# Where the weight products of a cross-attention and butterfly-FFN kernel stand among its last three attention steps

**Profile.** How to read it: one execution, slowest core, us unless ns; L and a number is a source line. 1 busy time by engine, 2 the same in 40 slices (tenths; PEclk the granted TensorE clock), 3 DMA queues, 4 the chain that set the end, 5 groups by cost and what they waited for, 6 DMA issues and landing times. The chain is left out here.

```text
span 541.5 us, 11115 instructions
## 1 busy us (share of the span) xinstructions
PE 468.1 (86%) x4202; PEld 393.0 (73%) x4202; DVE 321.7 (59%) x655; ACT 290.8 (54%) x534; POOL 179.7 (33%) x314
## 2 busy tenths in 40 slices
PE   0845848998998989999888679799999999999996
PEld 0633636786876858787675367589999899999985
DVE  5974838377685785867838745454453535545442
ACT  2551326567576666666538636356455455555451
POOL 4332524836558366423406700110220303113010
PEclk9976979699898998999899879899999999999999
DMA  8979999975969859489794000001010100101011
GB/s 288 295 197 190 283 178 319 177 221 158 171 211 191 217 157 187 169 169 239 215 189 100 5 1 2 0 2 39 0 39 0 39 5 33 39 0 39 1 39 40
DMA packets 30943, 65.56 MB, mean 121 GB/s; under 512 B 5186, under 2 KB 22338, under 8 KB 27458
## 3 DMA queue, kind: packets, MB, share of 16 engines
q1 hardware_dynamic: 30900, 64.97, 46.9%
HBM read 47.00 MB, written 17.56 MB: 119 GB/s over the span
## 5 line engine op out<-in xcount | busy, mean ns | idle before, releaser
L834 DVE TENSOR_REDUCE neg_max<-psum 128x4 f32<-128x512 f32 x128 | 81.9, 682 | 39.6 <-PE psum L1029 39.1
L1341 PEld LDWEIGHTS psum<-attend_mem,attend_mem 128*128 128x128 f32 x768 | 98.0, 191 | 3.3
L1341 PE MATMUL psum<-attend_mem,attend_mem 128*128 128x256 f32 x768 | 100.2, 283 | 0.0
L1295 DVE TENSOR_TENSOR attend_mem<-odd_stack_mem,attend_mem 128x512 fp32r<-128x512 f32 x64 | 48.5, 758 | 83.1 <-ACT attend_mem L1281 83.1
L1329 PE MATMUL psum<-project_mem,value_mem 128*128 128x512 f32 x384 | 96.2, 392 | 1.4 <-PEq L470 1.4
L1280 ACT ACTIVATE odd_stack_mem<-psum,hid_bias 128x512 f32<-128x512 f32 x64 | 44.2, 690 | 86.9 <-PE psum L1329 85.4
L1329 PEld LDWEIGHTS psum<-project_mem,value_mem 128*128 128x128 f32 x384 | 69.1, 189 | 13.7 <-issue 1.6
L685 ACT ACTIVATE exps_mem<-psum 128x512 f32<-128x512 f32 x128 | 68.7, 592 | 18.6 <-PE psum L1029 18.5
L1261 POOL TENSOR_TENSOR odd_stack_mem<-x_all,bias_sum 128x1024 f32<-128x1024 f32 x8 | 19.2, 2396 | 155.3 <-DMA out_x<-odd_stack_mem 134.5
L1029 PE MATMUL psum<-attend_mem,attend_mem 102*128 102x128 bf16 (+1 forms) x512 | 44.7, 226 | 15.3 <-issue 7.8
L617 POOL TENSOR_TENSOR project_mem<-project_mem,project_mem 128x512 bf16<-128x512 f32 x32 | 37.5, 1183 | 47.2 <-ACT project_mem L725 47.2
(11 more groups left out here) (105 smaller groups left out, 766.5 us busy)
## 6 DMA issues: line engine op xcount, KB each, us to landing
part_scr<-project_mem SPq DMA_DIRECT2D x32, 384.0 KB, 4.5
attend_mem<-part_scr SPq DMA_DIRECT2D x16, 384.0 KB
odd_stack_mem<-part_scr SPq DMA_DIRECT2D x16, 384.0 KB
x_all<-in_x SPq DMA_DIRECT2D x8, 512.0 KB, 3.6
project_mem<-in_ctx_t SPq DMA_DIRECT2D x8, 512.0 KB, 6.3
value_mem<-in_masks SPq DMA_DIRECT2D x8, 512.0 KB, 6.7
attend_mem<-part_scr SPq DMA_DIRECT2D x16, 256.0 KB
odd_stack_mem<-part_scr SPq DMA_DIRECT2D x16, 256.0 KB
```

Source lines behind the costliest of these rows:

```text
L834: nc.vector.tensor_reduce(neg_max[:, n, b, 4 * q:4 * q + 4], SLOT[slot][:, q, :].rearrange("p (h n) -> p h n", n=P), AX_X, ALU.max, negate ...
L1295: nc.vector.tensor_tensor(gl[:, buf], gf[:, buf], gh[:, buf].bitcast(F32), ALU.subtract)\
L1341: last = nc.tensor.matmul(Y[b // 2][:, (b % 2) * DM:(b % 2 + 1) * DM], t[:, c % HID_BUFS, tok], w[:, c, :], start=(c == 0 and i == 0 and b ...
```

**Old kernel.**

| what | value |
|---|---|
| median of three runs | 537.36 us (537.09 to 542.79) |
| the profiled execution | 543.24 us, span 541.5 us |
| TensorE busy | 468.1 us (86%) |
| VectorE, ScalarE, GpSimd busy | 321.7, 290.8, 179.7 us |
| mean granted TensorE clock | 0.938 |
| step 6, first to last score (timeline) | from about 248 us |
| step 7 (timeline) | from 283.84 us |
| step 8 (timeline) | from 316.95 us |
| output projection of step 8 (timeline) | from 344.08 us, then the FFN |

**Task.**

```python
x = x + xattn(layernorm(x), ctx, ctx)          # e / (1 + sum(e)), e = exp(scores - max)
h = layernorm(x) @ W_exp + b_exp               # 256 -> 1024
h = butterfly(h, up_weights)                   # 10 stages of 2x2 mixes, strides 1 to 512
h = gelu(h + up_bias)                          # exact gelu
h = butterfly(h, down_weights)                 # 10 stages
x = x + h @ W_con + b_con + down_bias          # 1024 -> 256
```

**Modification.** Five things move; each product, mix and score is still computed once.

- Step 7 keeps eight of the twelve up mixes, two in slot 0 and then one a slot; the last four go into slots 0 to 3 of step 8. VectorE and GpSimd alternate as owners (before, GpSimd had every third).
- In step 8 the order of the five products turns: first the transposed blocks and the two down products, then the two transposed up weights, in slots 0, 1, 3, 5, 7. The growing of the down blocks moves from slot 0 of step 8 to the end of step 7; the low part of the last product moves behind the slots of step 8, after the split of the attention output.
- The first scores of step 8 and the last transposed maxima are issued in step 7, ahead of its output projection.
- The split attention output of step 7 stands in the context tiles `ch`, `cl` and not in `ah`, `al`, which share memory with the exponentials.
- In step 6, block products alternate with the value products and with the two halves of the output projection.

```diff
-        PRODUCT_TURNS = (0, 1, 3, 4, 6)
+        PRODUCT_TURNS = (0, 1, 3, 5, 7)
+        BLOCKS_TURNED, DOWN_MADE, UP_TURNED = 0, (1, 2), (3, 4)
...
-        UP_MIX_TURNS = (1, 3, 4, 6, 7, 9, 10, 12)
+        UP_MIX_TURNS = {"up mixes": (2, 3, 4, 5, 6, 7, 8, 8, 8), "products": (9, 10, 11, 12, 12, 12, 12, 12, 12)}
...
-            return "pool" if butterfly == "down mixes" or n % 3 == 2 else "dve"
+            return "pool" if butterfly == "down mixes" or n % 2 else "dve"
...
+        def attn_parts(butterfly):
+
+            return (ch, cl) if butterfly == "up mixes" else (ah, al)
...
-                        if butterfly == "products" and i == 0:
+                        if butterfly == "products" and i == 5:
                             mixed(dve, "up mixes", 2 * N_PAIR, N_PAIR - 1)
                             nc.vector.tensor_tensor(hid_bias[:], pre[:, :, DM], upb[:], ALU.add).then_inc(bias_ready, 1)
-                        if butterfly == "products" and i == 0:
-                            for k in range(1, BLOCK_STAGES):
-                                grow_blocks(1, k)
-                        if butterfly == "products" and i - 1 in PRODUCT_TURNS and i != 4:
+                        if butterfly == "products" and i - 1 in PRODUCT_TURNS[1:]:
                             split_product_low(PRODUCT_TURNS.index(i - 1))
...
+                    if butterfly == "up mixes":
+                        for k in range(1, BLOCK_STAGES):
+                            grow_blocks(1, k)
                     if butterfly == "products":
 
+                        split_product_low(UP_TURNED[1])
                         split_ffn_tokens(dve, 0)
...
-                    if n == 0:
+                    if n == BLOCKS_TURNED:
                         pe.wait_ge(bank_free[1][1], use(1, "output", g))
+                        pe.wait_ge(grow, 2 * (BLOCK_STAGES - 1))
+                    elif n == DOWN_MADE[0]:
+                        pe.wait_ge(made_high, 1)
+                    else:
+                        pe.wait_ge(made_free, n - 1)
+                    if n == UP_TURNED[0]:
                         mixed(pe, "up mixes", 2 * N_PAIR, N_PAIR - 1)
...
-                        if attend and i < 2 * GB:
+                        if attend and i < 2 * GB and not (butterfly == "products" and i == 0):
...
+                        if butterfly == "up blocks" and i == 2 * GB + 1:
+                            exp_blocks(attend, 0)
                         if attend and half == 1 and n >= 1:
                             turn_heads(attend, n - 1)
-                        if attend and i == 0:
+                        if attend and i == 0 and butterfly != "products":
                             turn_max(attend, GB - 1)
...
-                        if butterfly == "up blocks" and i > 2 * GB:
-                            exp_blocks(attend, i - 2 * GB - 1)
-                        if value and i == 2 * GB:
-                            tokens_product("value", value, 0, ch, cl, 2)
-                        if value and i == 2 * GB + 1:
-                            tokens_product("value", value, 1, ch, cl, 2)
+                        if butterfly == "up blocks" and i == 2 * GB + 2:
+                            exp_blocks(attend, 1)
+                        late = butterfly == "up blocks"
+                        for c in range(2):
+                            if value and i == 2 * GB + c + late:
+                                tokens_product("value", value, c, ch, cl, 2)
...
+                    if butterfly == "up mixes":
+                        pe.wait_ge(max_in[0], 32 * G)
+                        score_half(0, use(0, "exp", maxima), maxima.start % 2, 0, SCORE_ROWS_M, True, with_masks)
+                        turn_max(maxima, GB - 1)
                     if attend:
                         if butterfly == "products":
                             pe.wait_ge(made_free, 4)
                         for c in range(2):
                             pe.wait_ge(pair_free[c], at(pair_table, "attn", attend) + 1)
                         for c in range(2):
-                            tokens_product("output", attend, c, ah, al, 3)
-                    if butterfly == "up blocks":
-                        exp_blocks(attend, 3)
+                            tokens_product("output", attend, c, *attn_parts(butterfly), 3)
+                            if butterfly == "up blocks" and c == 0:
+                                exp_blocks(attend, 3)
```

More of the change, by code:

```diff
@@ L400, in pairs_until @@
                 return N_PAIR // 4 * (maxima.n - 1) + (DOWN_MIX_TURNS[i] if i >= 0 else 0)
-            return UP_MIX_TURNS[i] if i >= 0 else 0
+            return UP_MIX_TURNS[butterfly][i] if i >= 0 else 8 if butterfly == "products" else 0
         def mix_pairs(butterfly, maxima, i):
-            if butterfly not in ("down mixes", "up mixes"):
+            if butterfly not in ("down mixes", "up mixes", "products"):
                 return []
@@ L449, in build @@
         flat = "p a b -> p (a b)"
-        made_pieces = [(w1h[:, k, :], w1l[:, k, :]) for k in range(KD)]
-        made_pieces += [(blocks[1 - last_block].rearrange(flat), None)]
+        made_pieces = [(blocks[1 - last_block].rearrange(flat), None)]
         made_pieces += [tuple(w[:, c:c + HC // 2, :].rearrange(flat) for w in (w2h, w2l)) for c in (0, HC // 2)]
+        made_pieces += [(w1h[:, k, :], w1l[:, k, :]) for k in range(KD)]
+        def attn_parts(butterfly):
+            return (ch, cl) if butterfly == "up mixes" else (ah, al)
         def use(s, name, g):
@@ L789, in step @@
                         take_rows(maxima, 2)
+                    if butterfly == "up blocks":
+                        take_blocks(0)
                     if value:
@@ L793, in step @@
                         take_values(value, 0)
-                    if butterfly == "up blocks":
-                        take_blocks(0)
-                    if value:
+                    if value and butterfly != "up blocks":
                         take_values(value, 1)
-                    if butterfly == "up blocks":
-                        take_blocks(1)
                     if attend:
@@ L802, in step @@
                             act.wait_ge(pair_full[c], at(pair_table, "attn", attend) + 1)
-                            nc.scalar.activation(ah[:, c, :], PAIR_BANK[c], ACT.Copy).then_inc(a_high, 1)
+                            nc.scalar.activation(attn_parts(butterfly)[0][:, c, :], PAIR_BANK[c], ACT.Copy).then_inc(a_high, 1)
                     if butterfly == "products":
@@ L811, in step @@
                     if butterfly == "up blocks":
+                        take_blocks(1)
+                        take_values(value, 1)
                         take_blocks(2)
@@ L967, in step @@
                         normalise(attend, GB - 1)
+                        high, low = attn_parts(butterfly)
                         for c in range(2):
                             dve.wait_ge(a_high, 2 * attend.n + c + 1)
-                            nc.vector.tensor_tensor(al[:, c, :], PAIR_BANK[c], ah[:, c, :].bitcast(F32),
+                            nc.vector.tensor_tensor(low[:, c, :], PAIR_BANK[c], high[:, c, :].bitcast(F32),
                                                     ALU.subtract).then_inc(pair_free[c], 1)
+                    if butterfly == "up mixes":
+                        for k in range(1, BLOCK_STAGES):
+                            grow_blocks(1, k)
                     if butterfly == "products":
+                        split_product_low(UP_TURNED[1])
                         split_ffn_tokens(dve, 0)
@@ L1133, in make_product @@
                 def make_product(g, n):
-                    if n == 0:
+                    if n == BLOCKS_TURNED:
                         pe.wait_ge(bank_free[1][1], use(1, "output", g))
-                        mixed(pe, "up mixes", 2 * N_PAIR, N_PAIR - 1)
[L1138 to L1143, removed]
+                        pe.wait_ge(grow, 2 * (BLOCK_STAGES - 1))
[4 more added lines that the diff above has]
+                    if n == UP_TURNED[0]:
+                        mixed(pe, "up mixes", 2 * N_PAIR, N_PAIR - 1)
                     for q in range(2):
-                        for j in range(4 if n < 3 else 2):
-                            if n < 2:
+                        for j in range(2 if n in DOWN_MADE else 4):
+                            if n in UP_TURNED:
+                                k = n - UP_TURNED[0]
                                 last = nc.tensor.transpose(SLOT[1][:, q, j * P:(j + 1) * P],
-                                                           pre[:, 4 * q + j, n * P:(n + 1) * P], ident[:, :])
-                            elif n == 2:
+                                                           pre[:, 4 * q + j, k * P:(k + 1) * P], ident[:, :])
+                            elif n == BLOCKS_TURNED:
                                 last = nc.tensor.transpose(SLOT[1][:, q, j * P:(j + 1) * P],
```

(2 more changed lines are left out.)

**Effect.** Change in run time: -0.73%.

The changed kernel takes 535.73 us (median of 20 runs, 531.88 to 538.07), the kernel before 539.15 us (20 runs, 535.66 to 542.84). The ratio is 0.9927 with a 95% interval of 0.9907 to 0.9946: 0.73% faster, about 3.9 us (the medians differ by 3.4 us), a little over half of the 6.8 us forecast. A run that lies over 1.5% above the fastest of its kernel is called slow and left out of the ratios; there was one, the profiled run of the third row in the table of experiments, 537.30 us where the other three took 529.13 to 533.13 us.

The account below looks back on a forecast made before the run. The prediction took the hand-over between engines from 271 to 347 us as the limit, with the FFN keeping TensorE filled. 3 + 2 + 2 + 1 - 1.2, about 6.8 us of 537.4, gave 530.6 us, between 526.5 and 536.0 us.

Parts of the forecast that it names:

- Step 8, forecast minus 2 us: In step 8 the 2.23 us wait for a low part goes, as the second product waits for the high part alone.
- Step 7, forecast 3 us: In step 7 fewer factors and pairs let GpSimd's idle 1.13 us shrink: 0.8 us in each of four turns, 3 us.
- End of step 7, forecast 2 us: Before step 7's output projection, early scores fill about 1 us of TensorE's idle 1.46 us; the clock might give 1 us more.
- a clock that holds: At step 7's end a granted clock that holds might give 1 us, since block growth would then hold back the residual.
- Step 6, forecast 1 us: The block products of step 6 lose two small waits, 1 us.
- Tail, forecast plus 1.2 us for the last low part: The last low part, 1.21 us, stands between attention split and last projection, which already waits 1.61 us: plus 1.2 us.
- The way to a slower end: Near 540 us if GpSimd's pairs delay step 7's maxima and the last low part lowers the clock into the FFN; slower 0.07.

Follow-up runs that it names:

- third row in the table of experiments: The changed kernel with the last product's low part of step 8 made before VectorE's last normalisation and the attention split; 531.88 us, 0.9855 of the kernel before.

**Why the prediction was right in direction and wrong in size.**

The direction was right: faster, and 535.73 us is inside the range of 526.5 to 536.0 us, just below its top. The size was wrong: 6.8 us forecast, 3.9 us measured, so it came out as "within 1%", which had a chance of 0.33, and not as "faster by over 1%" with 0.60. The main cause is step 8. The change makes steps 6 and 7 shorter by 6.5 us (2.8 us by the order in step 6 and 3.7 us by the mixes, each read from a profile with that part undone). But the way from the start of step 7's output projection to the FFN became 2.4 us longer, 40.8 us against 38.4 us in the two profiles, where the forecast had it shorter. Two low parts on VectorE do that. With both moved forward in VectorE's program this way took 36.6 us, and the kernel 0.9854 of the time before (0.9820 to 0.9888), where the change as made took 0.9927 (0.9907 to 0.9946). So about 3.9 us, as much as the change brought, were lost to where these two stand.

- **Step 8, forecast minus 2 us: the step that failed.** The prediction said the 2.23 us wait of a product for a low part goes, since the second product now waits for the high part alone. It does go. But the third product, the second down product, still waits for a low part, and the prediction did not look at what now stands ahead of that in VectorE's program. The four mixes that moved were counted as gone from step 7 and put at nothing in step 8. There a mix that waits for ScalarE's factors held VectorE for 6.82 us, the low part that could have run at 310.69 us ran at 313.78 us, and TensorE waited 1.61 us. With only the low parts put ahead of the mixes that wait was gone, and the second down product took 1.99 us and not 3.78 us. The way from the start of step 7's projection to that of the last one went from 33.9 to 32.3 us. That gain alone is not clear of noise in the time (0.9902, 0.9869 to 0.9935). The Trainium skill, "PSUM — Partial Sum Buffer", section "Engine vs sequencer instructions", has VectorE's queue as strictly first in, first out. This trace agrees: the ready low part stood from 310.69 to 313.78 us, 3.09 us, behind a mix that was not ready.
- **Step 8, other waits.** The block growth moved to step 7 delays the residual, and the first transposes wait 1.21 us for it (0.8 us in five other profiles); before it was 0.15 us. The prediction named this delay but priced it only inside the clock's gain.
- **Step 7, forecast 3 us: right.** With all twelve mixes put back in step 7, the step to its last weighing takes 21.4 us against 19.1 us and the hand-over behind it 5.9 us against 4.5 us: 3.7 us. GpSimd's turns, the times from one of its pairs to the next, went from 5.4, 6.05 and 5.9 us to 4.8, 4.8 and 4.7 us, 3.1 us in all, and its idle time ahead of these pairs, up to 1.13 us, is gone. The prediction's "about 5.9 us" fits the ends of its two rows; their starts lie 6.05 us apart, which does not change its sum.
- **End of step 7, forecast 2 us: half right.** The prediction wanted 1 us from the early scores and 1 us from the clock. Undoing the early scores costs 0.0022 of the time, 1.2 us (the intervals overlap), near the 1 us of scores. The other part, a clock that holds, was wrong: with the early scores in place the projection ran at the full clock in one profile and wholly or partly at the lower one in five.
- **Step 6, forecast 1 us: too small.** Putting its old order back cost 2.8 us in the trace. Three waits of 0.7 us went, and the prediction had counted two; the other 0.7 us are not such a wait. In time the loss was 0.0033, 1.8 us, with intervals that overlap.
- **Tail, forecast plus 1.2 us for the last low part: right in the trace, perhaps too small in time.** The last projection waits 2.54 us against 1.61 us, 0.93 us more, and 1.61 us again when the last low part is made earlier. But with that part alone moved the kernel took 0.9855 of the time before (0.9814 to 0.9897, three runs), 3.9 us less than the change as made. What makes up the difference to 0.93 us stays open, and with it how the 3.9 us divide between the two low parts.
- **The way to a slower end** was that TensorE would stand at the transposed maxima of step 7. It did not: its waits ahead of them are 0.3 us in all between 280.2 and 304.2 us.

**What to carry to other kernels.**

When work moves to a less loaded stretch, write down the in-order program of each engine there and look at what it now stands ahead of: here one mix that waited for ScalarE held the ready low part behind it for 3.09 us, while VectorE stood idle for 6.82 us. Place the instruction that the bottleneck engine waits for ahead of the filler, and let the filler wait. And price a moved piece twice, where it leaves and where it lands.

**What the runs showed of the hardware.**

TensorE's granted clock fell to the lower of its two levels (1.2 and 2.4 GHz; a projection row takes 0.41 us at the one and 0.28 us at the other) in every one of the eight profiles between 300 and 322 us, where its mean was 0.77 to 0.92. Where in that stretch it fell was not fixed by the kernel: with the same instructions up to there the projection of step 7 took 3.1 us in one profile and 5.5 us in another, and the fall came later in the first, in step 8. In two profiles it fell twice: with the last low part moved the mean was 0.50 from 306 to 309 us, 1.00 from 312 to 321 us, and 0.52 from 321 to 324 us, behind TensorE's wait of 1.61 us. Behind the same wait it stayed at the full clock in one of four profiles. One profile's stretch is thus good to about 2.4 us, the spread of that projection. Over the 20 runs of the changed kernel the mean clock was 0.944 to 0.957, the fastest run (531.88 us) at 0.956 and the slowest (538.07 us) at 0.945.
